# A routed feed-forward kernel: first routed tiles fetched in the shared stage, projections one round earlier, tokens read in place, waits moved to the uses

## What was changed

Three of the loads move. The second layernorm's vectors and the raw projection weights are fetched by the route stage. The shared stage reads its tokens from `xnT`, where they lie, and no longer through a copied tile. The weights and tokens of the first two routed tiles are fetched in the shared stage, by a new `fetch_tiles`, after the last round's residual; their buffers, the output tile `y_out` and its semaphores live for the whole program.

Projections follow their round by one round (`AFTER = 1`) in units 1 to 3, and the scale that they need is turned, stored and loaded a round earlier. The feed-forward's sync program no longer waits at its end for the stores of its outputs; the attention waits for them before its first load of `base` and its first gather of routed rows. The wait for the cleared accumulator and for the ones beside the values moves from the front of the attention's TensorE program to the first product with the values. The last three small steps of the picks' weights move into the first steps of the routed stage.

```diff
     # route stage, sync
+            sp.dma_start(vec[:, :], vecs).then_inc(vec_loaded, 16)
+            sp.dma_start(wp_raw[:, :, :], wqkv).then_inc(vec_loaded, 16)
...
+            sp.wait_ge(vec_loaded, 32)
     # shared stage
-    AFTER = 2
+    AFTER = 1
...
             m = n - AFTER
-            if 0 <= m < B and u < len(KINDS):
-                project(pe, m, u)
+            if 0 <= m < B and u > 0:
+                project(pe, m, u - 1)
...
-            if 0 <= n - (AFTER - 1) < B and u == UNITS - 1:
-                scale_tokens(dve, n - (AFTER - 1))
+            if 0 <= n - AFTER < B and u == 0:
+                scale_tokens(dve, n - AFTER)
...
+        def fetch_tiles(sp):
+
+            sp.wait_ge(step, TABLE + 13)
+            sp.wait_ge(tails_cleared, 16 * E)
+            sp.wait_ge(scattered, 16 * TOP_K * TB)
+            for n in range(2):
+                e = sp.value_load(tile_expert[0:1, n:n + 1], min_val=0, max_val=E - 1)
+                sp.dma_start(tile_w_raw[:, n, 0], experts[:, bass.ds(e, 1), :].rearrange("p o c -> p (o c)")
+                             ).then_inc(tile_w_loaded[n], 16)
+                first = sp.value_load(tile_slot[0:1, n:n + 1], min_val=0, max_val=SLOTS - T)
+                sp.dma_start(tile_xt[:, n], slots_dram[bass.ds(first, T)].rearrange("(n p) d -> p n d", p=P)
+                             ).then_inc(tile_xt_loaded[n], 16)
...
+            if n == B - 1:
+                fetch_tiles(sp)
     # feed_forward
-        def columns(q):
-            return xt[:, q % 2].rearrange("p n d -> p (n d)") if turned else ps_in[:, :]
+        def columns(n):
+            return ps_in[:, :] if by_tile else turned[:, n, :]
...
-                if by_tile and exists(n + 2):
+                if by_tile and exists(n + 2) and later(n, 0):
                     load_weights(n + 2, (q + 2) % R)
-                if exists(n + 2):
                     load_tokens(n + 2, (q + 2) % R)
...
-            for k, stored in enumerate(y_stored):
-                sp.wait_ge(stored, 16 * ((rounds + 1 - k) // 2))
     # attention: sync, gpsimd, tensor
+                if fixed(n) and n == 0:
+
+                    for stored in y_stored:
+                        sp.wait_ge(stored, 16 * B // 2)
...
+                if fixed(n) and n == 0:
+
+                    for k, stored in enumerate(y_stored):
+                        pool.wait_ge(stored, 16 * (B // 2 + (TILES + 1 - k) // 2))
...
+                if at_start(b, g) and m == 0 and h == 0:
+                    pe.wait_ge(out_cleared, 1)
+                    pe.wait_ge(v_ones, 3)
...
-            pe.wait_ge(out_cleared, 1)
-            pe.wait_ge(v_ones, 3)
```

More of the change, by code:

```diff
@@ L94, in prenorm_attention_moe @@
         ones = keep("ones", [P, P], F32)
+        diff = keep("diff", [P, TB], F32)
+        e_diff = keep("e_diff", [P, TB], F32)
+        total_weight = keep("total_weight", [P, TB], F32)
+        y_out = keep("y_out", [P, 2, NB, D], F32)
+        y_stored = [outer.enter_context(nc.semaphore(f"y_stored{k}")) for k in range(2)]
+        exp_ready = outer.enter_context(nc.semaphore("pick_exp_ready"))
+        weight_step = outer.enter_context(nc.semaphore("weight_step"))
+        tile_w_raw = keep("tile_w_raw", [P, 2, 1, 3 * HID], F32)
+        tile_xt = keep("tile_xt", [P, 2, NB, D], F32)
+        tile_w_loaded = [outer.enter_context(nc.semaphore(f"tile_w_loaded{k}")) for k in range(2)]
+        tile_xt_loaded = [outer.enter_context(nc.semaphore(f"tile_xt_loaded{k}")) for k in range(2)]
         env = locals()
@@ L110, in prenorm_attention_moe @@
                 "xnT": for_now("xnT", [P, B, T], F32),
+                "vec": for_now("vec", [P, 5], F32),
+                "wp_raw": for_now("wp_raw", [P, 3, D], F32),
             }
@@ L192, in attention_block @@
         env[k] for k in ("B", "T", "D", "NB", "DH", "HEADS", "GROUPS", "ROWS", "G_ALL"))
-    routed_dram, base_dram, ident, picks, slots = (
-        env[k] for k in ("routed_dram", "base_dram", "ident", "picks", "slots"))
+    routed_dram, base_dram, ident, picks, slots, y_stored, TILES = (
+        env[k] for k in ("routed_dram", "base_dram", "ident", "picks", "slots", "y_stored", "TILES"))
     UNITS = GROUP * NB
@@ L663, in route_block @@
                          "SPARE", "SLOTS"))
-    experts, shared_w, NE, HID, xnT = (env[k] for k in ("experts", "shared_w", "NE", "HID", "xnT"))
+    experts, shared_w, NE, HID, xnT, vec, vecs, wp_raw, wqkv = (
+        env[k] for k in ("experts", "shared_w", "NE", "HID", "xnT", "vec", "vecs", "wp_raw", "wqkv"))
     CHUNK = 4
@@ L704, in route_block @@
         shared_loaded = sem("shared_loaded")
+        vec_loaded = sem("vec_loaded")
         shared_hi_ready = sem("shared_hi_ready")
@@ L959, in top_two @@
         sb(name, [P, CB, E]) for name in ("eq1", "key1", "rest", "eq2", "key2", "both", "earlier", "place"))
-    m1, k1, m2, k2, diff, slot_no1, slot_no2 = (sb(name, [P, TB]) for name in (
-        "m1", "k1", "m2", "k2", "diff", "slot_no1", "slot_no2"))
+    m1, k1, m2, k2, slot_no1, slot_no2 = (sb(name, [P, TB]) for name in (
+        "m1", "k1", "m2", "k2", "slot_no1", "slot_no2"))
     region = sb("region", [P, E])
@@ L990, in pick @@
         q1, y1, rs, q2, y2, bo, ea, pl = (v[:, :, :] for v in (eq1, key1, rest, eq2, key2, both, earlier, place))
-        a1, b1, a2, b2, df = (chunk_of(v, c) for v in (m1, k1, m2, k2, diff))
+        a1, b1, a2, b2 = (chunk_of(v, c) for v in (m1, k1, m2, k2))
         rank = by_expert(rank8[:, :], CB)
@@ L1072, in shared_block @@
     xnT = env["xnT"]
-    (x, xn, base_dram, slots_dram, rows_out, picks, tile_expert, tile_slot, logits, rank8, numbers, before, ones,
-     zeros) = (env[k] for k in ("x", "xn", "base_dram", "slots_dram", "slots", "picks", "tile_expert", "tile_slot",
+    (x, xn, base_dram, slots_dram, rows_out, tile_expert, tile_slot, logits, rank8, numbers, before, ones,
+     zeros) = (env[k] for k in ("x", "xn", "base_dram", "slots_dram", "slots", "tile_expert", "tile_slot",
                                 "logits", "rank8", "numbers", "before", "ones", "zeros"))
+    diff, e_diff, exp_ready, vec, wp_raw, experts, SLOTS = (
+        env[k] for k in ("diff", "e_diff", "exp_ready", "vec", "wp_raw", "experts", "SLOTS"))
+    tile_w_raw, tile_xt, tile_w_loaded, tile_xt_loaded = (
+        env[k] for k in ("tile_w_raw", "tile_xt", "tile_w_loaded", "tile_xt_loaded"))
     CHUNKS, CB, PARTS, TABLE = (picker[k] for k in ("CHUNKS", "CB", "PARTS", "TABLE"))
@@ L1080, in shared_block @@
     ALONE = -(-(FIRST_UNIT + PICK_UNITS + 9) // (2 * UNITS)) * 2
-    SCALE, vecs, wqkv, ident, r2, q_dram, k_dram, v_dram, scale_dram = (
-        env[k] for k in ("SCALE", "vecs", "wqkv", "ident", "r2", "q_dram", "k_dram", "v_dram", "scale_dram"))
-    AFTER = 2
+    SCALE, ident, r2, q_dram, k_dram, v_dram, scale_dram = (
+        env[k] for k in ("SCALE", "ident", "r2", "q_dram", "k_dram", "v_dram", "scale_dram"))
+    AFTER = 1
     KINDS = "qkv"
@@ L1091, in sem @@
             return ctx.enter_context(nc.semaphore(name))
-        (sel1, sel2, upto, slot1, slot2, m1, m2, diff, slot_no1, slot_no2, region, ps_place, step, placed,
+        (sel1, sel2, upto, slot1, slot2, m1, m2, slot_no1, slot_no2, region, ps_place, step, placed,
          scattered, by_token, by_expert, pick, count_before) = (picker[k] for k in (
-            "sel1", "sel2", "upto", "slot1", "slot2", "m1", "m2", "diff", "slot_no1", "slot_no2", "region",
+            "sel1", "sel2", "upto", "slot1", "slot2", "m1", "m2", "slot_no1", "slot_no2", "region",
             "ps_place", "step", "placed", "scattered", "by_token", "by_expert", "pick", "count_before"))
-        e_diff, total = (sb(name, [P, TB]) for name in ("e_diff", "total_weight"))
         count, tiles, tiles_upto, slots_over, moved_by = (sb(name, [P, E]) for name in (
@@ L1106, in shared_block @@
         shift_of = sb("shift_of", [P, TILES])
-        vec = sb("vec", [P, 5])
-        wp_raw = sb("wp_raw", [P, 3, D])
         wp = sb("wp", [P, 3, D])
@@ L1116, in shared_block @@
         ps_made = ctx.enter_context(nc.psum_tensor("ps_made", [P, T], F32))
-        vec_loaded = sem("vec_loaded")
         weights_ready = sem("weights_ready")
@@ L1129, in shared_block @@
         made_stored = [sem("made_stored0"), sem("made_stored1")]
-        exp_ready = sem("pick_exp_ready")
-        weight_step = sem("weight_step")
         tails_cleared = sem("tails_cleared")
@@ L1200, in fold_norm @@
         def fold_norm(dve):
-            dve.wait_ge(vec_loaded, 32)
             dve.tensor_scalar(wp[:, :, :], wp_raw[:, :, :], vec[:, 0:1], None, ALU.mult).then_inc(weights_ready, 1)
@@ L1255, in while_scalar @@
                 act.wait_ge(bias_ready, 2)
-            if n == 0 and u == 3:
+            if n == 0 and u == 1:
                 act.wait_ge(scale_turned, 1)
@@ L1259, in while_scalar @@
             m = n - AFTER
-            if 0 <= m < B and u < len(KINDS):
-                read_made(act, m, u)
```

(68 more changed lines are left out.)

3 lines of the change are left out of this document (removed).

## The program it belongs to

```python
# x: (16, 512, 128) f32; 16 heads of 8; 8 experts, the best 2 per token; 2 shared experts; hidden size 256
def ffn(x, w1, w2, w3):
    return silu(x @ w1.T) * (x @ w3.T) @ w2.T
xn0 = layernorm(x)                                # without gain and bias
# attention: a second layernorm of xn0 with gain and bias, then
q, k, v = z @ Wq + bq, z @ Wk + bk, z @ Wv + bv
w = softmax(einsum('bnhd,bmhd->bnmh', q, k) * scale, axis=2)
attn = einsum('bnmh,bmhd->bnhd', w, v)
# experts
shared = sum(ffn(xn0, sw1[i], sw2[i], sw3[i]) for i in range(2))
rw, sel = top_k(xn0 @ router_w.T + expert_bias, 2); rw = softmax(rw)
routed = sum over experts e of combine[:, e] * ffn(xn0, w1[e], w2[e], w3[e])
out = x + attn + routed + shared
```

## Where the time went without the edit

| | |
|---|---|
| median of 3 runs | 1136.97 us (1133.84 to 1137.56) |
| the profiled execution's own time | 1136.44 us |
| its span in the trace | 1134.5 us |
| TensorE busy | 1044.8 us (92%) |
| VectorE busy | 954.7 us (84%) |
| ScalarE busy | 868.9 us (77%) |
| GpSimd busy | 552.8 us (49%) |
| granted TensorE clock, mean | 0.966 of full speed |
| a store of a tile's output, issue to landing (median) | 3.3 us |

### One profiled run, no edit

The page is one execution under the profiler, slowest core; times in us unless marked ns, Lnnn a source line. Parts: engine busy times, 40 slices in busy tenths (PEclk is TensorE's granted clock), DMA queues, the critical chain, the costliest instruction groups (busy, mean ns, idle before and its releaser), DMA issues.

```text
span 1134.5 us, 26388 instructions
## 1 busy us (share of the span) xinstructions
PE 1044.8 (92%) x8319; PEld 565.2 (50%) x8319; DVE 954.7 (84%) x1333; ACT 868.9 (77%) x1678; POOL 552.8 (49%) x579
## 2 busy tenths in 40 slices
PE   4479999995999999879999999999999999999997
PEld 2257777763778888623333333333333333333333
DVE  6868775643868788789999999999999999999992
ACT  4346666654667777639999998989898998989897
POOL 0467777603533333135546645644564465356532
PEclk9679999997999999959999999999999999999999
DMA  8134677545676666414444543444354444435420
GB/s 246 33 119 168 206 237 253 181 171 172 184 206 178 188 178 183 120 40 113 102 104 97 124 95 80 117 107 104 86 123 98 96 109 112 99 77 121 103 54 25
DMA packets 126739, 147.83 MB, mean 130 GB/s; under 512 B 12640, under 2 KB 78624, under 8 KB 126624
## 3 DMA queue, kind: packets, MB, share of 16 engines
q1 hardware_dynamic: 118432, 129.53, 43.0%
q0 software_dynamic: 8192, 16.79, 4.7%
HBM read 64.46 MB, written 43.55 MB: 95 GB/s over the span
## 4 chain that ended last, share of the span: by engine, by line
PE 41%; DVE 6%; issue 5%; ACT 3%; POOL 1%; DMA 1%; SPq 0%; ACTq 0%; POOLq 0%; DVEq 0%
PE ps_out L501 19%; PE ps_t L486 19%; DVE maxima L620 6%; PE ps_s L467 2%; ACT probs L599 2%; ACT oT L584 1%; PE ps_t L511 1%; PE ps_s L476 1%; POOL routed L404 1%; DMA v_in<-v_dram 0%; POOL total L427 0%; SPq L152 0%; DMA routed<-routed_dram,slot_tile 0%; ACTq L595 0%; DVE attn L634 0%
## 5 line engine op out<-in xcount | busy, mean ns | idle before, releaser
L620 DVE TENSOR_REDUCE maxima<-ps_s 128x2 f32<-128x1024 f32 x512 | 588.1, 1218 | 15.6 <-PE ps_s L476 14.2
L599 ACT ACTIVATE probs<-ps_t 128x512 f32<-128x512 f32 x1024 | 539.0, 600 | 64.4 <-PE ps_t L486 54.1
L486 PE MATMUL ps_t<-q_stack,k_stack 32*128 32x512 f32 x1024 | 325.8, 498 | 1.1 <-ACT probs L599 0.6
L501 PE MATMUL ps_out<-probs,v_one 128*18 128x256 f32 x4096 | 322.5, 387 | 1.6 <-issue 1.6
L476 PE MATMUL ps_s<-k_stack,q_stack 32*128 32x512 f32 x1024 | 261.1, 507 | 10.8 <-POOL v_one L432 6.0
L486 PEld LDWEIGHTS ps_t<-q_stack,k_stack 32*128 32x128 f32 x1024 | 148.4, 183 | 231.2 <-issue 118.4
L1062 POOL DMA_INDIRECT slots_dram<-xn,slot_in x128 | 138.4, 1082 | 85.2 <-issue 40.9
L1552 POOL TENSOR_TENSOR t_w<-t_w_raw,t_w 128x768 fp32r<-128x768 f32 x39 | 72.6, 1861 | 160.9 <-ACT t_w L1650 160.9
L404 POOL DMA_INDIRECT routed<-routed_dram,slot_tile x128 | 122.0, 953 | 36.5 <-issue 34.2
L501 PEld LDWEIGHTS ps_out<-probs,v_one 128*18 128x18 f32 x4096 | 69.1, 96 | 121.6 <-ACT probs L599 66.5
L476 PEld LDWEIGHTS ps_s<-k_stack,q_stack 32*128 32x128 f32 x1024 | 96.3, 185 | 19.1 <-DVE maxima L620 11.4
(11 more groups left out here) (170 smaller groups left out, 1502.3 us busy)
## 6 DMA issues: line engine op xcount, KB each, us to landing
k_stack<-k_terms SPq DMA_DIRECT2D x64, 256.0 KB, 3.7
q_stack<-q_terms SPq DMA_DIRECT2D x64, 256.0 KB, 4.5
t_w_raw<-experts_dram SPq DMA_DIRECT2D x39, 384.0 KB, 3.2
t_xt<-slots_dram SPq DMA_DIRECT2D x39, 256.0 KB, 3.7
routed_dram<-t_y_out SPq DMA_DIRECT2D x39, 256.0 KB, 3.3
xn<-x_dram SPq DMA_DIRECT2D x16, 256.0 KB, 5.4
s_xt<-xnT SPq DMA_DIRECT2D x16, 256.0 KB, 3.9
s_res<-x_dram SPq DMA_DIRECT2D x16, 256.0 KB, 3.0
```

What stands on the lines that cost most here:

```text
L486: pe.matmul(ps_t[:, at, :], k_stack[rows, g, m * P:(m + 1) * P], q_stack[rows, g, :], start=True, stop=True, tile_position=(j * ROWS, 0)). ...
L501: mm = pe.matmul(ps_out[j * ROWS:j * ROWS + 2 * PAIR_ROWS, cols], v_one[:, par, m, g * GROUP + j, c0:c0 + 2 * PAIR_ROWS], probs[:, m, j, c ...
L599: act.activation(probs[:, m, j, :], ps_t[:, at, :], ACT.Exp).then_inc(t_freed, 1)
L620: dve.tensor_reduce(maxima[:, par, j * NB + n:(j + 1) * NB + n + 1:NB], ps_s[:, at], AX_X, ALU.max).then_inc(s_freed, 1)
```

## Measured

New time over old: 0.9884, so faster.

The changed kernel takes 1123.53 us (median of four runs, 1122.69 to 1124.47) against 1137.16 us for the kernel before, four runs beside them: a ratio of 0.9884 with a 95% interval of 0.987 to 0.9898, 13.6 us faster. The profiled span is 1121.3 us, 13.2 us under the 1134.5 us of before.

A forecast was written before the change was run, and what follows sets the result against it. TensorE was taken to limit the shared rounds, VectorE's maxima and TensorE to alternate in the attention, and every engine to wait at handovers; 4.0 + 10.6 - 2.5 + 4.3 = 16.4 us faster gave 1120.5 us, range 1114 to 1127 (8 in 10).

The forecast's parts named there:

- Route to shared: Last logits to first shared product: 5.6 us falls to about 1.6 with tokens and raw projection weights on chip, gain 4.0.
- Shared to routed: Last down product to first routed product: 8.3 us instead of 18.9, projections ending beside the last down products, gain 10.6.
- Routed to attention: Last output's copy to first maximum: 6.1 us of landing, then clearing tiles, falls to about 1.8, gain 4.3.
- Given back by the projections: Round 1 of the shared stage: three projections of about 1 us each enter where TensorE is nearly full, costing 2.5 us.
- The strongest way to a slower kernel: Shared rounds: scale's DRAM trip and wait for scattered tokens cost 20 us, about 1141 us; slower by over 0.3%: chance 0.03.

## Looking back

### Why the prediction was right, and which term was wrong

The main cause of the 13.6 us is that the engines stand idle for less time at the three handovers between stages. In the traces the three became 3.9, 10.6 and 3.7 us shorter, 18.2 us together. About 7.6 us of that were lost again inside the shared stage, and the routed stage was 2.1 us shorter, which the forecast did not have. The forecast said 16.4 us faster (1120.5 us, range 1114 to 1127) and the kernel takes 1123.5 us. The mechanism was right; that the time lies only 3 us off is partly luck, since a loss 5.1 us larger than forecast was partly made up by the routed stage's 2.1 us.

- **Route to shared: 4.0 us forecast, 3.9 measured.** From the last logits to the first shared product it took 5.63 us, with two loads on the way, and now takes 1.73 us. No run put this part back alone; it rests on the two traces.
- **Shared to routed: 10.6 us forecast, 10.6 measured** (from the end of the last down product, one with a feed-forward's second matrix, to the first routed product: 18.9 to 8.3 us). The forecast added this up from 5 us up to the start of the routed stage and 3 us for the split of the weights; the trace has 5.5 and 2.9. One content differs: the shared stage no longer waits for its last output to land, but it still waits for the stores of the last projections, which land at 261.58, 0.5 us before the next stage starts. Two pieces of like size make up the gain. With the fetch of the first tiles alone taken out, the kernel took 1131.4 us, and its trace shows 10.2 us instead of 4.8 from the last output to the first routed product, with TensorE waiting for the tokens' load. With the projections alone put back to two rounds behind, it is 14.1 us instead of 8.7 from the last down product to the first routed one (some 0.5 us of it is that run's wait for its last scale). The Trainium skill, "DMA: Bandwidth & Descriptors", section "Rules for kernel authors", says to issue a transfer early and wait on its semaphore late, so that its fixed cost is hidden; the trace agrees, with 5.4 us for the first tiles' loads.
- **Routed to attention: 4.3 us forecast, 3.7 measured** in the trace. With the store's landing waited for and the clearing of the tiles put ahead of the first product again, the stretch returned from 2.5 to 6.1 us and the kernel took 1128.5 us.
- **Given back by the projections: 2.5 us forecast, 7.6 measured.** This is the term that was mis-sized. I counted TensorE's time for three projections that enter round 1, and took all later rounds as unchanged, since TensorE does the same work in them. By the starts of its up products, those with the first and third matrix, round 1 became 3.4 us longer (9.67 to 13.07): about 1.7 us for the three projections (0.46, 0.45 and 0.81 us from each one's start to the next product's in an undisturbed round) and 1.44 us in which TensorE waited for the first scaled tokens. The later rounds became 0.35 us longer each where nothing else disturbs them, 11.42 to 11.77 us, 4.1 us together, because the change also moved the projections within the round. The scaled tokens that the projections read now come too late for the first projection's weight load, which makes 0.16 us. ScalarE now reads the value product right before it reads the down product, and the next round's first down product waits for this second read, which makes 0.20 us. With that one read moved behind the other, a round took 11.53 us and the kernel 1119.7 us. With the projections in their old units (the first three of a round's four steps), still one round behind, a round took 11.42 us and the kernel 1118.2 us.
- **What the shift was worth as it was made: nothing that can be measured.** With the projections put back to two rounds behind and all else changed, the kernel took 1122.7 us (1120.2 to 1125.5). By its trace the shift's gain at the end is 5.3 us and its cost in the rounds 7.1 us; about 1.1 us of that gain may come from that run's waits for its last scales. One round behind, in the old units and with the fetch issued behind the last scale, the kernel is 4.4 us faster than that (1122.7 to 1118.2).
- **The routed stage: no gain forecast, 2.1 us measured.** In the trace of before, TensorE waited up to 1.5 us for the tokens of three tiles around 310 to 324 us, where the stacks are loaded as well; after the change two such waits are left, of 0.5 and 0.9 us. No run isolates why, and part of it is spread: in the other kernels measured, which change this stage at most in its first two loads, it took 206.5 to 207.6 us, against 206.2 in the changed kernel and 208.3 before.

The strongest way to a slower kernel, a scale that arrives late and a wait for all scattered tokens, cost little: TensorE waited 1.44 us for the first scaled tokens, once (part of the 7.6 us above), and the fetch of the tiles had been issued by 244.9 us, 17 us before their use.

### What to carry to other kernels

Between stages, count what every engine waits for: first loads, landings of last stores, cleared tiles. Such waits came off the end time nearly whole here, because every engine stood in them. When work moves by a round, check its place within the round as well: a read that is placed one step ahead of another, or data that come a little late, are paid for in every round and can use up what the shift saves once (here 7.1 us in the rounds against 5.3 us at the end). A round that got longer with the same work and no idle time is read from the starts of neighbouring products, not from the busy share.

### What the runs showed of the hardware that was not expected

A product that starts on time can still lose time through its weight load. The wait for the scaled tokens holds back the first projection's weight load, which before the change ran 0.23 us ahead of its product. Where it began only with the product, the product behind started 0.56 instead of 0.46 us later; in the run with the value's read moved, the projection itself was on time and the 0.10 us were lost all the same. The Trainium skill, "TensorE: Matmul & The Clock Gate", section "Step-by-step: what each phase is for", says that products stay in program order and only weight loads are pulled ahead; the trace agrees as far as it goes, since the up products that stand behind the late projection started behind it, at 195.54, and the load that ran ahead before the change (190.17 for a product at 190.40) is the one that now waits.

A handover is also paid for behind it. On the way to the routed stage and on the way to the attention, with TensorE idle, the granted clock fell from 1.00 to 0.50 (from the 2.4 to the 1.2 GHz level), in the shortened handovers as in the long ones, and the next products ran at it: the routed stage's for 3.0 us before the change and 2.9 after, the attention's for 24.9 and 23.7. So the change took out idle time and won little of this back.

Most of the attention's batches take 38.97 us each, but two take more in every trace, and not the same: the ninth 39.6 to 41.2 us, and the last but one 40.8 us before the change, 41.7 after it, 43.4 in the run without the fetch. In that last but one batch the granted clock stood at 0.50 for 3.4 us in the changed kernel and for 6.8 us in the run without the fetch, and at 1.00 throughout before the change; what makes these batches longer in the first place no run shows. That is the size of the differences between single runs, and the reason why handovers were compared by their own stretch and not by the span.
